# mu as three extra rows of the score contraction, tanh without a bias operand

### What does this kernel compute?

```python
scores = jnp.einsum('bhqd,bhkd->bhqk', q, k) / scale      # scale = 8
scores = jax.nn.sigmoid(scores - mu) * jnp.exp(scores)
scores = scores / jnp.sum(scores, axis=-1, keepdims=True)
out = jnp.einsum('bhqk,bhkd->bhqd', scores, v)
```

### What was edited?

A key tile now has 67 rows for each head: 64 of the head and three of ones. A query tile has 64 rows of the head and three that hold -8 mu, split into three bf16 parts. The score matmul of a head contracts over 67 rows, both heads from row 0 of the array on, where before head 0 took rows 0 to 63 and head 1 rows 64 to 127. The tile of scores then holds 8 (s - mu), and the tanh needs no bias tile; exp carries the factor exp(-mu), which cancels in the ratio. The three rows are filled once at the start. The larger tiles are paid for in SBUF by placing four of the eight `xb` tiles of the layer norm in the `att` tiles.

```diff
-        kb = [sb(big, f"kb{i}", [128, 512], BF16) for i in range(4)]
+        kb = [sb(big, f"kb{i}", [HR, 2, 512], BF16) for i in range(4)]
-        qt = [sb(big, f"qt{i}", [128, 512], BF16) for i in range(2)]
+        qt = [sb(big, f"qt{i}", [HR, 2, 512], BF16) for i in range(2)]
...
+        DVE.wait(tok_id)
+        DVE.step(ts(mc[0][:], mu_sb[:], -60.0, -8.0, AX.max, AX.mult))
+        for i in range(3):
+            DVE.step(cp(mcb[:], mc[0][:]))
+            DVE.step(cp(mc[1][:], mcb[:]))
+            DVE.step(tt(mc[0][:], mc[0][:], mc[1][:], AX.subtract))
+            if i == 0:
+                DVE.step(tt(mc[2][:], mc[1][:], idf[:, 64:65], AX.mult))
+            else:
+                DVE.step(stt(mc[2][:], mc[1][:], idf[:, 64 + i:65 + i], mc[2][:], AX.mult, AX.add))
+        for t in kb:
+            DVE.run(lambda e, t=t: e.memset(t[64:HR, :, :], 1.0))
+        for t in qt:
+            for h in range(2):
+                tok_mu = DVE.sig(cp(t[64:HR, h, :], mc[2][64:HR, :].to_broadcast([HR - 64, 512])))
...
-        xb = [sb(pro, f"xb{i}", [128, D]) for i in range(8)]
+        xb = [sb(pro, f"xb{i}", [128, D])[:] for i in range(4)]
+        for a in att[1:]:
+            a = a[:].rearrange("p b w -> p (b w)").bitcast(F32)
+            xb += [a[:, 0:D], a[:, D:2 * D]]
...
-            k_ok[G] = SP.dma(dK[G % 4], kb[G % 4][:], ktd[p, g])
+            k_ok[G] = SP.dma(dK[G % 4], kb[G % 4][0:64, :, :],
+                             ktd[p, g].rearrange("(h r) n -> r h n", h=2))
...
             for h in range(2):
-                r = slice(64 * h, 64 * h + 64)
-                f = mm(sc[n % 2][:, 512 * h:512 * (h + 1)], kb[G % 4][r, 128 * j:128 * (j + 1)],
-                       qt[u % 2][r, :], True, True, (64 * h, 0))
+                f = mm(sc[n % 2][:, 512 * h:512 * (h + 1)], kb[G % 4][:, h, 128 * j:128 * (j + 1)],
+                       qt[u % 2][:, h, :], True, True)
...
-            ACT.run(act(tb[n % 4][:], sc[n % 2][:], AF.Tanh, bias=mub[:], scale=0.0625))
+            ACT.run(act(tb[n % 4][:], sc[n % 2][:], AF.Tanh, scale=0.0625))
```

More of the change, by code:

```diff
@@ L24 @@
 NW = 6
+HR = 67
 MAGIC = float(0x5F3759DF)
@@ L187, in build @@
         wb = [sb(big, f"wb{i}", [128, 1024], BF16) for i in range(NW)]
-        kb = [sb(big, f"kb{i}", [128, 512], BF16) for i in range(4)]
+        kb = [sb(big, f"kb{i}", [HR, 2, 512], BF16) for i in range(4)]
         vb = [sb(big, f"vb{i}", [128, 4 * VW], BF16) for i in range(4)]
-        qt = [sb(big, f"qt{i}", [128, 512], BF16) for i in range(2)]
+        qt = [sb(big, f"qt{i}", [HR, 2, 512], BF16) for i in range(2)]
+        mc = [sb(big, f"mc{i}", [128, 1]) for i in range(3)]
+        mcb = sb(big, "mcb", [128, 1], BF16)
         s0 = sb(big, "s0", [128, 512])
@@ L431, in load_x @@
                 SP.wait(x_nm[t - 8])
-            x_ld[t] = SP.dma(dX[t % 8], xb[t % 8][:], xkv_d[128 * t:128 * (t + 1), :])
+            x_ld[t] = SP.dma(dX[t % 8], xb[t % 8], xkv_d[128 * t:128 * (t + 1), :])
         def norm_step(s):
@@ L455, in norm_step @@
                 ACT.wait(g_rs[g], x_tr.get(t - 4))
-                x_nm[t] = ACT.sig(act(xn[t % 4][:], xb[t % 8][:], AF.Identity,
+                x_nm[t] = ACT.sig(act(xn[t % 4][:], xb[t % 8], AF.Identity,
                                       scale=rs[:, g % 2, j:j + 1], bias=rn[:, g % 2, j:j + 1]))
@@ L635, in load_q @@
             SP.wait(st_q[units[u]])
-            q_ok[u] = SP.dma(dQ[u % 2], qt[u % 2][:], qd[units[u][0], units[u][1]])
+            q_ok[u] = SP.dma(dQ[u % 2], qt[u % 2][0:64, :, :],
+                             qd[units[u][0], units[u][1]].rearrange("(h r) n -> r h n", h=2))
         def scores(n):
             u, G, j = n // KS, n // 4, n % 4
-            PE.wait(k_ok[G], q_ok[u])
+            PE.wait(k_ok[G], q_ok[u], tok_mu)
             if n >= 2:
@@ L769, in build @@
         pro_end += [(m, m.v) for m in dX]
+        DVE.wait(x_nm[NT - 1])
         ring.free = [x_ev[NT - 1], ring1.free[0]]
```

### Where does the old version spend its time?

The page is one execution under the profiler, slowest core; times in us unless marked ns, Lnnn a source line. Parts: engine busy times, 40 slices in busy tenths (PEclk is TensorE's granted clock), DMA queues, the critical chain, the costliest instruction groups (busy, mean ns, idle before and its releaser), DMA issues.

```text
span 4438.9 us, 58459 instructions; the slowest of 8 cores (4428.2 to 4438.9 us)
## 1 busy us (share of the span) xinstructions
PE 3276.9 (74%) x14994; PEld 1198.3 (27%) x15282; DVE 3345.6 (75%) x4028; ACT 4099.4 (92%) x4275; POOL 216.3 (5%) x360
## 2 busy tenths in 40 slices
PE   4556888888788888777777677777777777777775
PEld 3333333333333333332222121222221122111112
DVE  5565788878877887777776688788877887877665
ACT  4667999999999999999999999999999999999970
POOL 0000011001100110100000100000000000000000
PEclk9777899899989998996878796887797879766666
DMA  6442333233333332444444721112112111211110
GB/s 211 157 169 102 117 123 121 94 121 123 122 94 120 123 125 85 146 136 122 128 131 128 147 65 43 42 43 81 43 43 73 52 46 39 74 44 44 46 32 19
DMA packets 251967, 419.14 MB, mean 94 GB/s; under 512 B 30466, under 2 KB 213762, under 8 KB 241412
## 3 DMA queue, kind: packets, MB, share of 16 engines
q1 hardware_dynamic: 226564, 335.68, 24.4%
q0 software_dynamic: 25088, 79.71, 5.6%
HBM read 352.36 MB, written 71.30 MB: 95 GB/s over the span
## 4 chain that ended last, share of the span: by engine, by line
ACT 67%; issue 16%; PE 8%; DVE 7%; ACTq 1%; DVEq 0%; DMA 0%; SPq 0%; POOL 0%
ACT tb L104 51%; ACT eb L104 14%; PE bg L95 4%; DVE wb L122 3%; PE op L95 2%; PE sc L96 1%; ACT xn L104 1%; PE sc L95 1%; ACTq L54 1%; PE bg L100 1%; ACT xnt L104 0%; DVE stat L463 0%; DVE y L114 0%; DVE rt L118 0%; ACT th L104 0%
## 5 line engine op out<-in xcount | busy, mean ns | idle before, releaser
L104 ACT ACTIVATE tb<-sc,mub 128x1024 bf16<-128x1024 f32 x2048 | 3205.4, 1633 | 46.6 <-PE sc L96 45.3
L122 DVE SCALAR_TENSOR_TENSOR wb<-tb,eb 128x1024 bf16<-128x1024 bf16 x2048 | 2499.3, 1224 | 937.7 <-ACT eb L104 868.4
L104 ACT ACTIVATE eb<-sc 128x1024 bf16<-128x1024 f32 x2048 | 3086.4, 1545 | 0.0
L96 PE MATMUL sc<-qt,kb 64*128 64x512 bf16 x4096 | 934.7, 444 | 866.8 <-ACT eb L104 842.5
L95 PE MATMUL op<-wb,vb 128*128 128x512 bf16 x3860 | 1441.0, 456 | 61.4 <-issue 39.1
L96 PEld LDWEIGHTS sc<-qt,kb 64*128 64x128 bf16 x4096 | 252.3, 94 | 1783.4 <-issue 1781.4
L95 PEld LDWEIGHTS op<-wb,vb 128*128 128x128 bf16 x4096 | 245.5, 101 | 616.0 <-issue 615.9
L95 PE MATMUL bg<-b_wv,xnt 128*128 128x256 bf16 (+1 forms) x2560 | 304.4, 262 | 72.3 <-DVE kev L113 71.6
L95 PE MATMUL bg<-xnt,b_wk 128*128 128x512 bf16 x1000 | 297.9, 410 | 8.1 <-ACT xn L104 2.1
L95 PEld LDWEIGHTS bg<-b_wv,xnt 128*128 128x128 bf16 x2560 | 229.0, 104 | 177.6 <-issue 82.6
L104 ACT ACTIVATE xnt<-bg 128x1024 bf16<-128x1024 bf16 x64 | 66.0, 1030 | 98.4 <-PE bg L100 98.4
(11 more groups left out here) (139 smaller groups left out, 1598.9 us busy)
## 6 DMA issues: line engine op xcount, KB each, us to landing
vb<-vd SPq DMA_DIRECT2D x512, 192.0 KB, 2.4
kb<-ktd SPq DMA_DIRECT2D x512, 128.0 KB, 2.3
xnt<-xnd SPq DMA_DIRECT2D x64, 1024.0 KB, 5.6
xb<-xkv SPq DMA_DIRECT2D x64, 512.0 KB, 3.7
vd<-vev POOLq DMA_DIRECT2D x128, 192.0 KB, 3.9
vxb<-vd SPq DMA_DIRECT2D x128, 192.0 KB, 2.4
xnd<-xnt POOLq DMA_DIRECT2D x16, 1024.0 KB, 4.5
ktd<-kev POOLq DMA_DIRECT2D x128, 128.0 KB, 2.0
```

What stands on the lines that cost most here:

```text
L96: return lambda e: e.matmul(out, lhsT, rhs, start=start, stop=stop, tile_position=tp)
L104: return lambda e: e.activation(out, in_, func, **kw)
L122: return lambda e: e.scalar_tensor_tensor(out, a, s, b, op0=op0, op1=op1)
```

### How fast was the old version?

| | |
|---|---|
| median of 3 runs | 4435.54 us (4435.02 to 4443.97) |
| profiled execution, its own time | 4440.81 us |
| span of the slowest core in it (core 0) | 4438.9 us |
| spans of the eight cores | 4428.2 to 4438.9 us |
| granted TensorE clock, cores 0 to 3 | 0.825 to 0.829 |
| granted TensorE clock, cores 4 to 7 | 0.740 to 0.758 |
| TensorE matmul busy | 3276.9 us (74%) |
| VectorE busy | 3345.6 us (75%) |
| ScalarE busy | 4099.4 us (92%) |

### Faster or slower?

Run time went down by 2.8%.

| | before | after |
|---|---|---|
| median of the runs compared | 4439.76 us | 4314.9 us (4304.03 to 4332.54) |
| ratio, 95% interval | | 0.9723 (0.9687 to 0.9758) |
| slowest core of the profiled execution | 4438.9 us (core 0) | 4330.6 us (core 5) |
| median span, cores 0 to 3 / 4 to 7 | 4429.3 / 4437.0 us | 4294.8 / 4314.7 us |
| granted clock, cores 0 to 3 / 4 to 7 | 0.827 / 0.753 | 0.829 / 0.765 |

A forecast was written before the change was run, and what follows sets the result against it. ScalarE was taken to set the pace of 2048 steps, with TensorE binding in the projections' stage on the slowest cores. Sum: 4436 - 105 + 15 + 4 = 4350 us, range 4265 to 4450.

The forecast's parts named there:

- The term for the operand: Each tanh on ScalarE: bias tile costs 88 ns, removal worth 180 us over 2048 steps if nothing else binds, 4255 us.
- The longer score matmuls: TensorE, each step: two heads run serially, 0.11 us more at full clock, 0.15 at 0.77, some 0.3 at half.
- The loss in the projections' stage: Core 5, 400 to 2000 us: roughly 835 steps add some 125 us to TensorE, so no gain on the slowest cores.
- 15 for the clock: Other 1200 steps: some 15 us off a 105 us gain, where filler matmuls stand between steps at half clock.
- 4 for the fill: Filling the extra rows: paid once, a few us, 4 in the sum.
- The way to a slower kernel: TensorE at a lower clock binds in most steps, 0.1 us over the old pace in half, about 4500 us; slower: 0.11.
- The clock: carried over: TensorE's extra work priced at the clocks of before: full, half, and 0.77 on core 5 in the projections' stage.

### Why was the prediction nearly right, and where it was off?

**The main cause.** The kernel is faster because the tanh reads no bias operand any more. ScalarE sets the pace of 2048 steps, each a tanh and an exp over the same 128x1024 tile, and the bias operand made the tanh 88 ns longer. With that one operand taken out of the kernel before, and nothing else changed, it took 4268.2 us and not 4435.0; with the operand put back into the changed kernel it took 4489.0 us and not 4314.9. That is 167 and 174 us for the operand, in the two surroundings.

**The term for the operand: right.** The prediction read it, 88 ns, from the means of tanh and exp in one page and multiplied by the number of steps, 180 us. Measured were 167 and 174. So this step held, in size and in cause. The Trainium skill gives the price too ("ScalarE: Activation LUTs", section "What ACT_TABLE_LOAD costs"): each per-partition pointer operand adds about 93 ns. The traces come near it, with 88 ns in the mean and 0.08 to 0.10 us from one start to the next.

**The longer score matmuls: right for the two levels of the clock, wrong for the mix.** The prediction had the two score matmuls of a step run one after the other where before they ran side by side, for 0.11 us more at full clock and some 0.3 us at half (1.2 GHz). From the first of them to the value matmuls the traces show 0.43 us and not 0.32 at full clock. At half clock, on core 4, it was 0.54 us before and is 0.81 us after, 0.27 us more:

```profile
4100.17 0.61 PE L96 MATMUL sc<-qt,kb 64*128 64x512 bf16 x2 [0.34 <-ACT eb L104]
...
4100.71 1.03 PE L95 MATMUL op<-wb,vb 128*128 128x512 bf16 x2
```

```profile
4019.26 1.44 ACT L105 ACTIVATE tb<-sc 128x1024 bf16<-128x1024 f32 x1
...
4019.93 1.01 PE L96 MATMUL sc<-qt,kb 67*128 67x512 bf16 x2
...
4020.74 1.06 PE L96 MATMUL op<-wb,vb 128*128 128x512 bf16 x2
...
4021.09 1.44 ACT L105 ACTIVATE tb<-sc 128x1024 bf16<-128x1024 f32 x1
```

For a mean clock of 0.77 the prediction took 0.15 us. That does not follow from its own two values: a mean of 0.77 is full clock for about 54% of the time and half clock for the rest, and 0.11 and 0.3 us in these shares make about 0.2 us.

**The loss in the projections' stage: the term that was mis-sized.** The prediction added these 0.15 us a step to the time for which TensorE was busy on a slow-clocked core between 400 and 2000 us, found more work than fits, and gave up the whole gain of that stage. On core 5, the slowest, the stage gained all the same: 834 steps ran in it where 816 had, 18 more at some 1.92 us each, or about 35 us. TensorE's busy time there went from 1.82 us a step (1488.75 / 816) to 1.87 us (1557.72 / 834), 0.04 us more and not 0.15. With the 0.2 us that its own values give, the forecast would have been further off, so its nearness is in part luck. In the rest of the kernel it was too hopeful: core 5 gained 107 us in all (4437.4 - 4330.6), so some 72 us outside that stage, where the forecast had 105 less 15 for the clock and 4 for the fill, 86 us. The two errors pull against each other. The remaining difference is one of executions: the forecast of 4350 us was worked out for cores at a clock of 0.77 in that stage, and the execution that had such cores took 4332.5 us, but the median of the four is 4314.9. In all, the change gave back 47 us against the kernel with only the operand gone, where the prediction had 95 (4350 - 4255).

**The way to a slower kernel.** The prediction gave a chance to TensorE being held at a lower clock and binding in most steps, to end at about 4500 us. (By its own 0.1 us, in half of the 2048 steps, it would be nearer 4540.) This did not come: the mean clock was 0.829 and 0.765 on the two dies where it had been 0.827 and 0.753. What the rest of the change costs without its gain is seen with the operand back in: 54 us over the kernel before.

**The clock: carried over, and for this change nearly right.** The prediction priced the extra columns at the clocks of the kernel before. The mean came out so, and in the projections' stage core 5 had 0.77 in both. But a clock carried over hides what the loss hangs on. A score matmul over 67 rows and one over 128 take the same time at the same clock, and were not granted the same clock. With 128 rows, where the 61 more rows add zero, the mean clock of every core was 0.97 in four of five executions and the kernel took 4239.2 us; with 96 rows 0.92 (in the profiled execution) and 4268.6 us; with the 67 rows of the change 0.75 to 0.83 and 4314.9 us. Instructions, columns and loads are the same in the three. At 128 rows the serial matmuls cost nothing that can be seen: ScalarE was busy for 1598 of 1600 us of the projections' stage, and the kernel is faster than the one that kept the pair of 64-row matmuls and lost only the operand, 4268.2 us (whose own clock was 0.81 to 0.87; a pair at 0.97 was not run). So the 47 us that the change gave back went to the extra columns at half clock, not to the columns as such. Half clock alone is not enough for it: in the fence above, where only score and value matmuls run, the tanhs still start 1.83 us apart, against 1.81 us at full clock. The loss comes where matmuls of the projections or of the feed-forward part stand between the steps, as on core 5 at 1202 us, where four of them, started 0.43 us apart at half clock, held the scores back and ScalarE stood idle for 0.71 us. The fill of the extra rows and the borrowed tiles took some 8 of the 47 us, which is not clear of the noise.

**What stays open.** In the kernels with 96 and 128 rows the queries hold only zeros in the rows from 64 on, as mu is 0, and the keys hold ones; whether live data in those rows would be granted the same clock was not tried. In a kernel in which each head contracts over the 128 rows of both heads' keys, the rows with zero queries hold live keys. It took 4250.3 us, and cores 4 to 7 had 0.97 there as well, but cores 0 to 3 had 0.86 in the same execution. With 128 rows and ones, too, cores 4 to 7 had only 0.84 in one of five executions. So the rows do not settle the clock alone; what made these differences no run here shows.

### What carries over to other kernels?

Where ScalarE sets the pace, compare the means of its instructions of equal shape: an operand that one has and the other has not is priced there directly, and a constant that it carries can go into the matmul before it, as here. When a change adds work to an engine off the critical path, look at what the granted clock will be and not only at the columns: TensorE at half clock turned 0.11 us a step, which full clock hides, into waits. And try filling unused rows of a short contraction with zeros before accepting such a loss; here one constant changed from 67 to 128 gave 76 us (4314.9 - 4239.2).

### What did the runs show of the hardware that was not expected?

In these runs the granted TensorE clock was the higher the more rows the score matmuls used, at the same number of instructions and columns. It is plainest in the last steps, where almost only score and value matmuls run, by the windows of core 4 from 4000 to 4100 us. The columns are the window, its length, the busy time of TensorE, its weight loads, VectorE, ScalarE and GpSimd with the number of instructions of each (x), the granted clock, the DMA share and GB/s. The first line is the changed kernel with its 67 rows, the second the same with 96 rows, the third with 128:

```profile
4000.00:4100.00 100.00, 96.16 (x218) 23.29 (x217) 70.06 (x62) 99.58 (x110) 0.00 (x0) 0.53 0.16 46
```

```profile
4000.00:4100.00 100.00, 69.60 (x214) 19.48 (x217) 73.60 (x69) 99.58 (x110) 0.00 (x0) 0.82 0.14 42
```

```profile
4000.00:4100.00 100.00, 55.73 (x217) 17.59 (x220) 71.06 (x65) 100.00 (x111) 0.00 (x0) 1.00 0.12 35
```

The number of matmuls is the same, 214 to 218, and the clock goes from 0.53 to 0.82 to 1.00. Cores 0 and 5 of the changed kernel had 0.53 there too, so this is not one die. The kernel before, with its pair of 64-row matmuls side by side, had 0.62 in that window on core 4, 0.60 on core 0 and 0.52 on core 5. ScalarE did nearly the same number of instructions in all three lines, 110 and 111: with only score and value matmuls to run, half clock cost it next to nothing, though TensorE was busy for 96 of the 100 us.
